# Two of four transposes brought forward by one slot, for three uses of one PSUM bank

**Trace summary.** One profiled execution on the slowest core, in us unless ns is written; L12 is line 12 of the kernel. 1 busy time (PEld: TensorE's weight loads), 2 busy tenths in 40 slices (PEclk: granted clock), 3 DMA queues, 4 the chain that ended last, 5 costly groups with the idle time before them and its releaser, 6 DMA issues.

```text
span 1087.0 us, 19812 instructions
## 1 busy us (share of the span) xinstructions
PE 1035.9 (95%) x7252; PEld 578.1 (53%) x7252; DVE 908.5 (84%) x1831; ACT 710.1 (65%) x1031; POOL 496.2 (46%) x733
## 2 busy tenths in 40 slices
PE   7998999999999999999999999999999999999997
PEld 6754445454555545454555545455554545455467
DVE  3787779899898989889898989989898988989267
ACT  2046667676677767676777766777676767676652
POOL 5513101846157451865237451765239261523325
PEclk8999999999999999999999999999999999999999
DMA  5401400041001400032001500023000410000000
GB/s 202 53 2 39 67 2 12 21 73 24 21 6 37 75 2 22 21 56 41 3 20 31 79 8 23 22 36 60 1 22 2 78 18 22 2 2 21 2 21 21
DMA packets 22385, 34.54 MB, mean 32 GB/s; under 512 B 3600, under 2 KB 12944, under 8 KB 21904
## 3 DMA queue, kind: packets, MB, share of 16 engines
q1 hardware_dynamic: 21904, 32.75, 15.2%
q10 hardware_dynamic: 384, 0.52, 0.2%
HBM read 12.29 MB, written 4.19 MB: 15 GB/s over the span
## 4 chain that ended last, share of the span: by engine, by line
PE 73%; ACT 19%; issue 4%; DVE 1%; POOL 1%; DMA 1%; SPq 0%; ACTq 0%; POOLq 0%; DVEq 0%
PE ps_s L611 21%; ACT prob L883 17%; PE ps_o L627 10%; PE ma L731 9%; PE ma L719 6%; PE ma L720 5%; PE ma L721 4%; PE mb L673 3%; PE ma L705 3%; PE ma L583 2%; PE ps_m L597 2%; PE mb L688 1%; PE mb L694 1%; PE mb L650 1%; PE mb L643 1%
## 5 line engine op out<-in xcount | busy, mean ns | idle before, releaser
L1044 DVE TENSOR_REDUCE row_max<-ps_m 128x1 f32<-128x512 f32 x1024 | 661.3, 683 | 111.3 <-PE ps_m L597 109.0
L883 ACT ACTIVATE prob<-ps_s 128x1024 f32<-128x1024 f32 x512 | 525.0, 1025 | 272.4 <-PE ps_s L611 261.3
L611 PE MATMUL ps_s<-q_stack,k_stack 26*128 26x512 f32 x1024 | 265.7, 494 | 34.5 <-ACT prob L883 24.8
L627 PE MATMUL ps_o<-prob,v_aug 128*32 128x512 f32 x2048 | 272.8, 605 | 0.0
L611 PEld LDWEIGHTS ps_s<-q_stack,k_stack 26*128 26x128 f32 x1024 | 104.4, 181 | 314.6 <-ACT prob L883 249.6
L597 PE MATMUL ps_m<-k_stack,q_stack 24*128 24x512 f32 x1024 | 257.0, 494 | 0.3
L719 PE MATMUL ma<-feat_rest,wgu_sb 128*128 128x256 f32 x472 | 144.8, 307 | 0.0
L720 PE MATMUL ma<-feat_high,wgu_sb 128*128 128x256 f32 x472 | 132.4, 281 | 0.0
L721 PE MATMUL ma<-feat_high,wgu_sb 128*128 128x256 f32 x472 | 132.1, 280 | 0.0
L731 PE MATMUL ma<-wd_sb,hid 128*128 128x256 f32 x448 | 115.4, 395 | 0.0
L719 PEld LDWEIGHTS ma<-feat_rest,wgu_sb 128*128 128x128 f32 x472 | 88.6, 188 | 29.1 <-DVE hid L1088 16.4
(11 more groups left out here) (184 smaller groups left out, 1217.8 us busy)
## 6 DMA issues: line engine op xcount, KB each, us to landing
q_stack<-feat_hi SPq DMA_DIRECT2D x124, 64.0 KB
xT_sb<-in_xT SPq DMA_DIRECT2D x8, 512.0 KB, 3.6
xr<-in_x SPq DMA_DIRECT2D x16, 256.0 KB, 2.9
q_stack<-feat_lo SPq DMA_DIRECT2D x62, 64.0 KB
out<-xr SPq DMA_DIRECT2D x15, 256.0 KB, 2.2
k_stack<-feat_hi SPq DMA_DIRECT2D x64, 32.0 KB
prob<-in_wg SPq DMA_DIRECT2D x1, 1024.0 KB, 6.2
prob<-in_wu SPq DMA_DIRECT2D x1, 1024.0 KB, 8.2
```

What stands on the lines that cost most here:

```text
L611: mm = nc.tensor.matmul(ps_s[:, n % 2, :], k_stack[b.parity][rows, g // GROUPS, kt * P:(kt + 1) * P], q_stack[b.parity][rows, place:place ...
L627: mm = nc.tensor.matmul(ps_o[32 * at:32 * at + 32, :], v_aug[b.parity][:, kt, g, :], prob[:, (4 * quad + i) % 8, :], start=(quad % 8 == 0) ...
L883: nc.scalar.activation(prob[:, at:at + 2, :], ps_s[:, :, :], ACT.Exp, scale=SCALE).then_inc(exp_done, 1)
L1044: nc.vector.tensor_reduce(row_max[:, q % 2, qt % 2, g, place % 4:place % 4 + 1], ps_m[:, max_bank(b, n), :], AX.X, ALU.max).then_inc(maxed, 1)
```

**Timings so far.**

- measured, median of 3: 1087.85 us (1087.51 to 1088.48)
- the profiled execution: 1088.81 us, of which the span is 1087.0 us
- TensorE matmul busy: 1035.9 us, 95%
- VectorE busy: 908.5 us, 84%
- ScalarE busy: 710.1 us, 65%
- GpSimd busy: 496.2 us, 46%
- L611, key-major scores: idle before: 34.5 us, 24.8 of it until the exponential (L883)
- one exponential (L883), mean: 1025 ns, 512 of them
- chain that ended last: PE 73%, ACT 19%, issue 4%
- granted TensorE clock: 0.994 of full speed

**Computes.**

```python
q = (x @ Wq.T).reshape(B, S, 32, 8).transpose(0, 2, 1, 3)      # k, v: 8 heads
q = q * cos + rotate_half(q) * sin                             # k likewise
scores = einsum('bhqd,bhkd->bhqk', q, repeat(k, 4)) * scale
out = einsum('bhqk,bhkd->bhqd', softmax(scores), repeat(v, 4)) @ Wo.T
x = layernorm(x + out)
h = silu(x @ w_gate) * (x @ w_up)
x = layernorm(x + keep_2_largest_of_4(h) @ w_down)
```

**Change tried.** Three uses are split: `xT1` (slot 8, second half), `xT0` (slot 24, second half) and `ott2` (slot 26, second half). Their first two transposes are issued in the second half of the slot ahead, between its scores and its PV. The other two stay. The bank is signalled full after the second pair, so what reads it is not moved. The four transposes of `xT` are reordered so that the first pair needs only the first 128 tokens of the half batch, and waits only for those. The same code serves all eight batches; the end of the last one has its own `xT1` and stays as it was.

```diff
+EARLY = {(slot - 1, half): (name, stage) for (slot, half), name, stage in MB_USES if name in ("xT0", "xT1", "ott2")}
...
-            def side_mb(step, name, b):
+            def side_mb(step, name, b, which=slice(0, 4)):
...
-                    for t in range(2):
-                        for h in range(2):
-                            mm = nc.tensor.transpose((ma if g % 2 else mb)[:, (2 * t + h) * P:(2 * t + h + 1) * P],
-                                                     oT_sb[:, (2 * h + t) * P:(2 * h + t + 1) * P], id_f[:])
+                    for t, h in ((0, 0), (0, 1), (1, 0), (1, 1))[which]:
+                        mm = nc.tensor.transpose((ma if g % 2 else mb)[:, (2 * t + h) * P:(2 * t + h + 1) * P],
+                                                 oT_sb[:, (2 * h + t) * P:(2 * h + t + 1) * P], id_f[:])
...
-                    pe.wait_ge(ln_done[0], Unit(b, half).count(2, 2))
-                    for kc in range(KC):
-                        for t in range(2):
-                            mm = nc.tensor.transpose(mb[:, (2 * kc + t) * P:(2 * kc + t + 1) * P],
-                                                     xr[:, 2 * half + t, kc * P:(kc + 1) * P], id_f[:])
+                    pe.wait_ge(ln_done[0], Unit(b, half).count(2, 1 if which.stop == 2 else 2))
+                    for t, kc in ((0, 0), (0, 1), (1, 0), (1, 1))[which]:
+                        mm = nc.tensor.transpose(mb[:, (2 * kc + t) * P:(2 * kc + t + 1) * P],
+                                                 xr[:, 2 * half + t, kc * P:(kc + 1) * P], id_f[:])
...
-                mm.then_inc(ma_filled if last_outputs else mb_filled, 1)
+                if which.stop == 4:
+                    mm.then_inc(ma_filled if last_outputs else mb_filled, 1)
...
+                        if (slot, half) in EARLY:
+                            name, stage = EARLY[slot, half]
+                            b = step.plus(LAG[stage])
+                            if b.real and not (first and name == "pT2"):
+                                side_mb(step, name, b, slice(0, 2))
                         for name, stage in mb_uses(step, slot, half):
                             b = step.plus(LAG[stage])
                             if b.real and not (first and stage == "A" and name.startswith("qkv")):
-                                side_mb(step, name, b)
+                                side_mb(step, name, b, slice(2, 4) if (slot - 1, half) in EARLY and not (first and name == "pT2") else slice(0, 4))
```

More of the change, by code:

```diff
@@ L686, in side_mb @@
                     w = KV * HD if u == K0 else P
-                    for tt in range(TT):
+                    for tt in range(TT)[which]:
                         mm = nc.tensor.transpose(mb[0:w, tt * P:(tt + 1) * P], qk[:, tt, at:at + w], id_f[:])
```

**Estimate beforehand.** TensorE was taken as the bound, except in half slots bound by ScalarE's exponential. 15 x 0.29 + 8 x 0.22 = 6.1 us, less a fifth, gave about 4.9 us: 1083.0 us, range 1080.8 to 1086.3 us.

**After the run.** New time over old: 0.997, so close to no change.

| | before | after |
|---|---|---|
| median | 1087.84 us (22 runs) | 1084.80 us (22 runs) |
| lowest and highest | 1087.16, 1090.27 | 1083.99, 1088.89 |
| ratio, with its 95% interval | | 0.997 [0.9963, 0.9977] |
| profiled execution, its span | 1088.81, 1087.0 us | 1084.57, 1082.7 us |
| granted TensorE clock in it | 0.994 | 0.997 |

The kernel became 3.0 us faster by the medians; the forecast was 4.9 us. The profiled executions differ by more, 4.2 us, of which 1.3 us lie ahead of the first key-major scores (63.71 us against 62.38 us), where the change has done nothing yet; from the first of these scores to the last it is 2.9 us. The clock is not the cause: the 18 runs of the changed kernel with a granted clock of 0.996 or 0.997 have a median of 1084.73 us, and 24 runs of the kernel before with the same clock, taken beside the first four experiments, one of 1087.51 us.

What follows compares the result with a forecast made beforehand.

Steps and rivals of the forecast that it cites:

- TensorE bounds the half slots with four transposes: Second halves with four transposes: no idle time on TensorE, transposes 0.59 us, PV 0.99 us, next scores at once.
- a hole of 0.32 us: Second halves with PV alone: PV to next scores 1.31 us for 0.99 us of work; ahead of `ott2` 0.23 us free.
- two transposes cost half of four, 0.30 us: The moved pair: 0.30 us, by half of the 0.59 us that four transposes take.
- each `xT` gives 0.29 us and each `ott2` 0.22 us: Gain per use in the split half slots: 15 x 0.29 + 8 x 0.22 = 6.1 us.
- a fifth is lost where ScalarE or VectorE is behind: Halves where the gain turns into a wait: a fifth off the 6.1 us, leaving about 4.9 us.
- the rival, ScalarE's packed copies taking the gain back: Slots after `xT0` and `xT1`: 0.29 us returns as exponential waits, `ott2` pair costs 0.07 us eight times; 1088.4 us, no separate chance.

Runs made afterwards that it cites:

- the first four experiments: Against the changed kernel: both pairs side by side, 1087.52 us; one pair each side of PV, 1091.68 us; all four transposes ahead, 1088.03 us; `ott2` unsplit, 1084.32 us.

**Why the prediction was right in direction and range, and too high in its gain.**

The main cause of the gain: in three second halves of each batch TensorE was the limit, and in the second half one slot ahead it stood idle, waiting for an exponential (the hole). Two transposes moved from the one to the other, the full half slots went from 2.02 to 1.80 us, the others from 1.74 us (1.65 us ahead of `ott2`) to 1.80 us, and the kernel from 1087.84 to 1084.80 us. So it is filled idle time that pays, and being early does not pay as such. With all four transposes moved ahead the time was 1088.03 us, that of before. For `ott2` the hole had then only moved: the half slot ahead 0.37 us longer, its own 0.37 us shorter. `xT0` still gained 0.22 us a use, but each `xT1` cost 0.08 us, since TensorE waited 0.17 us there for the layernorm's output, and TensorE lost 0.15 us a batch in slot 28, where it waited for VectorE.

- That TensorE bounds the half slots with four transposes and the exponential those with PV alone, and that a hole of 0.32 us (0.23 us ahead of `ott2`) can be filled: right. The waits of the scores for exponentials fell from 24.8 us to 19.7 us, 4.4 us of it behind the three half slots that took a first pair.
- That two transposes cost half of four, 0.30 us: wrong, and the step of the sum that failed. They take 0.37 us. A block between scores and PV costs 0.15 us once and 0.11 us a transpose: one, two, three and four took 0.26, 0.37, 0.48 and 0.59 us. (A block is a run of transposes issued one behind the other.) So the full half slot got 0.22 us shorter instead of 0.29 us, and the half slot ahead, where the pair overfills the hole of 0.32 us, grew by 0.05 us for `xT` and 0.15 us for `ott2`, instead of by nothing and 0.07 us. With both pairs in one half slot, one on each side of PV, the kernel took 1091.68 us, 4.1 us more than before, of which 3.5 us are the price of the second block where there is no hole (0.15 us for each of 23). With both pairs side by side, each behind its own waits, it took 1087.52 us, so the waits are not the price.
- That each `xT` gives 0.29 us and each `ott2` 0.22 us, 6.1 us in all: the half slots give 0.16 us for `xT1`, 0.23 us for `xT0` (0.06 us of it in slot 24's first half, which the prediction didn't count) and 0.06 us for `ott2`, 3.4 us. With `xT0` and `xT1` split and `ott2` whole the kernel took 1084.32 us: `ott2` brings nothing that these runs can see.
- That a fifth is lost where ScalarE or VectorE is behind: not seen in this kernel. All half slots away from the change agree within 0.02 us, and ScalarE had 0.76 us to spare before the exponential of slot 25's second half. The discount of 1.2 us brought the forecast nearer to the time by luck. VectorE came near it, though: in slot 28 VectorE's last read ahead of the projection ended 0.12 us later behind the scores than before (0.48 us against 0.36 us), which cost nothing, and with all four transposes ahead, at 0.61 us, it cost the 0.15 us a batch.
- That the rival, ScalarE's packed copies taking the gain back, was unlikely: right. The exponential of slot 25's first half did start right behind the copies, but the projection that TensorE had in hand there, 1.9 us long, covered it.
- That the time would be 1083.0 us, in 1080.8 to 1086.3 us: 1084.80 us lies inside, 1.8 us above the point. By the mis-sized pair the sum of the gains was 2.7 us too high (6.1 us against 3.4 us), and the discount hid 1.2 us of that; the other 0.3 us of the miss lie between the 3.4 us of the half slots and the 3.0 us of the medians.

**What to carry to other kernels.**

Where neighbouring stretches have different limits, find the hole by the start-to-start length of the stretch that waits, less the length of the same work where nothing waits, and move about as much as fits. Look also at what the stretch left behind is bound by then, and at which other engine comes due: here VectorE was the next. Don't size a part by dividing the whole: here a block of transposes between scores and PV had a fixed cost of 0.15 us, as much as 1.4 transposes, so that a split in two gained 0.22 us less what the hole didn't take of the 0.37 us: 0.17 us from a hole of 0.32 us, 0.08 us from one of 0.23 us. A piece that joined whole-array work paid no second fixed cost: with the first pair issued behind the FFN's projection, in the first half of the same slot, that half slot grew by 0.22 us and the other got as much shorter (1087.52 us against 1087.49 us).

**What the runs showed of the hardware.**

- Going from the scores (26 rows) to whole-array transposes and on to PV (32 columns) costs 0.15 us more than the transposes' own 0.11 us each: blocks of one, two, three and four took 0.26, 0.37, 0.48 and 0.59 us, nearly all within 0.01 us. The record of one transpose says 0.27 us; the spacing inside a block says 0.11 us, and that is what counts.
- The loss seems to be paid partly on the way in and partly on the way out. With a pair put behind the FFN's projection, the pair took 0.31 us to the next scores (522.67 to 522.98), 0.09 us over its own 0.22 us, and the projection's block got 0.09 us shorter (1.92 us before, 521.71 to 523.63; 1.83 us with the pair, 520.84 to 522.67), as it no longer ended at the scores. That leaves 0.06 us for the way in, if the way on to PV costs what the way to the scores does; this is an estimate from these lines, not measured by itself.
- The second pair's semaphore waits, put into the middle of a block of four transposes, cost nothing that shows (0.59 us with and without).
- After a wait for the exponential, the first scores of slot 24 ran alone for 0.13 us (521.15 to 521.28) before the others joined, 0.06 us of which the change took away (518.87 to 518.94 after it). The max scores in slots 0, 20, 24 and 28 stand behind one more semaphore wait than others (`stack_in`), and those of slots 0 and 28 start 0.13 and 0.10 us behind the first scores too, likewise after a wait for the exponential. With all four transposes ahead, where TensorE did not wait ahead of slot 24, the delay there was gone. That fits a cost of the added wait after idle time; no run took the wait away.
